# Two waves of loads, merged tables, single-pass mask matmuls, one bias row, late splits and more idle matmuls in a two-layer gated cross-attention and expert kernel

## The edit

- Nine small tables become two loads, `first` and `later`, and SP asks for the second half of wA, the rest of x, `later` and all big weights only when the first half of wA has landed. GpSimd asks for `sel` after the rotated queries instead of at the start.
- The mask is made on GpSimd and enters the score banks by four fp32r matmuls with `eye_r`, before the turns of x, instead of eight f32 ones after the query products.
- The values are taken as two matmuls on a doubled context behind the query products, without bias; bv @ Wo + bo is made once as one row, multiplied out once and added to x on VectorE.
- ScalarE splits three more weight units between the exponentials.
- In layer 0 GpSimd makes the last four `w_lo` and both `wa_lo` ahead of the first `h_lo`, not between them.
- Idle matmuls: 4 for 3 after `pass_a`, 8 for 4 before layer 1's experts and without the wait for `c_yd`, and one of 256 columns behind the turns of both expert stages.

```diff
+    return {"eye": eye, "sel": sel, "first": [rope, head_of, barred], "later": [vsel, tri0, tri1]}
...
+FIRST = {"cos_k": (0, 64), "sin_k": (64, 128), "cos_q": (128, 192), "sin_q": (192, 256), "head_of": (256, 260),
+         "barred": (260, 324), "cols": (324, 324 + len(COLS)), "pad": (324 + len(COLS), 340 + len(COLS))}
+LATER = {"vsel": (0, 64), "tri0": (64, 80), "tri1": (80, 144), "rw": (144, 144 + E0 + E1),
+         "kmask": (156, 156 + NB * NCTX // 4), "rows": (156 + NB * NCTX // 4, 156 + NB * NCTX // 4 + NROWS)}
+NFIRST, NLATER = FIRST["pad"][1], LATER["rows"][1]
...
             sp.dma_start(tiles_x[:, 1], rows_x[:, 1]).then_inc(xq_loaded, 16)
-            for at, loaded in ((0, wq_loaded), (2, wk_loaded), (4, wvo_loaded)):
-                sp.dma_start(wA[:, at:at + 2, :], ins["wA"][:, at:at + 2, :]).then_inc(loaded, 16)
-            sp.dma_start(rows[:, :], ins["rows"]).then_inc(rows_loaded, 16)
+            sp.dma_start(wA[:, 0:4, :], ins["wA"][:, 0:4, :]).then_inc(wqk_loaded, 16)
+            sp.wait_ge(wqk_loaded, 16)
+            sp.dma_start(wA[:, 4:6, :], ins["wA"][:, 4:6, :]).then_inc(wvo_loaded, 16)
+            sp.dma_start(line[:, 0:2 * P], ins["line"]).then_inc(line_loaded, 16)
             sp.dma_start(tiles_x[:, 0], rows_x[:, 0]).then_inc(xr_loaded, 16)
+            sp.dma_start(later[:, :], ins["later"]).then_inc(later_loaded, 16)
             for n, (at, width) in enumerate(W0_PIECES):
                 sp.dma_start(w0_raw[:, at:at + width], ins["w0"][:, at:at + width]).then_inc(w0_loaded[n], 16)
-            for dst, name in ((kmask[:, :, :], "kmask"), (wo1[:, :, :], "wo1")):
-                sp.dma_start(dst, ins[name]).then_inc(late_loaded, 16)
+            sp.dma_start(wo1[:, :, :], ins["wo1"]).then_inc(late_loaded, 16)
             for n, (at, width) in enumerate(WA_PIECES):
...
-            pool.dma_start(sel[:, :], ins["sel"]).then_inc(sel_loaded, 16)
-            pool.wait_ge(rw_loaded, 16)
+            pool.wait_ge(first_loaded, 16)
+            pool.tensor_copy(barred[:, :], pad).then_inc(pool_own, 1)
+            pool.wait_ge(pool_own, 1)
+            pool.tensor_tensor(barred[:, :], barred[:, :], C("barred"), ALU.add).then_inc(pool_own, 1)
+            pool.wait_ge(pool_own, 2)
+            pool.tensor_scalar(mneg[:, :], barred[:, :], 1.0, BARRED, ALU.min, ALU.mult).then_inc(a_barred, 1)
+            pool.wait_ge(eye_loaded, 16)
+            pool.tensor_copy(eye_r[:, :], eye[:, :]).then_inc(a_eye_r, 1)
+            pool.wait_ge(later_loaded, 16)
             for r0, c0, n in ((0, 0, E0), (2 * E0, E0, E1)):
                 pool.tensor_copy(rw_r[:, r0:r0 + n], rw[:, c0:c0 + n]).then_inc(pool_own, 1)
-            pool.wait_ge(pool_own, 2)
+            pool.wait_ge(pool_own, 4)
             for r0, c0, n in ((0, 0, E0), (2 * E0, E0, E1)):
                 ins_ = pool.tensor_tensor(rw_r[:, r0 + n:r0 + 2 * n], rw[:, c0:c0 + n],
                                           rw_r[:, r0:r0 + n].bitcast(F32), ALU.subtract)
             ins_.then_inc(rw_ready, 1)
             pool.wait_ge(a_q, 1)
+            pool.dma_start(sel[:, :], ins["sel"]).then_inc(sel_loaded, 16)
             for u in range(W0_EARLY):
                 if u == 5:
                     pool.wait_ge(c_chi, 1)
@@ -494,13 +507,12 @@
             for u in range(W0_EARLY, W0_EARLY + W0_NEXT):
                 w0_lo_part(u)
             pool.wait_ge(S_OF[L0.name].gates, 1)
-            h_low(L0, 0)
-            for u in range(1, L0.units):
-                if W0_EARLY + W0_NEXT + u // 2 < L0.units and u % 2:
-                    w0_lo_part(W0_EARLY + W0_NEXT + u // 2)
+            for u in range(W0_EARLY + W0_NEXT, L0.units):
+                w0_lo_part(u)
+            for n in range(len(WA_PIECES)):
+                wa_lo_part(n)
+            for u in range(L0.units):
                 h_low(L0, u)
...
-            def keep_clock_up(n, spare=wo1[:, :, :]):
+            def keep_clock_up(n, spare=wo1[:, :, :], to=0, parts=4):
 
                 for _ in range(n):
-                    pe.matmul(bank[0][:, :], eye[:, :], spare.rearrange("p a b -> p (a b)"), start=True, stop=True)
+                    pe.matmul(bank[to][:, 0:parts * P], eye[:, :], spare[:, 0:parts, :].rearrange("p a b -> p (a b)"),
+                              start=True, stop=True)
 
             def pass_a():
-                bo, bv, ones = (line[0:1, k * P:(k + 1) * P] for k in range(3))
-
+                bo, ones = line[:, 2 * P:3 * P], line[:, P:2 * P]
+                zeros = g2[:, :, :].bitcast(F32)
+
+                pe.wait_ge(a_zero, 1)
                 pe.wait_ge(ctxT_loaded, 16)
-                pe.wait_ge(wk_loaded, 16)
+                pe.wait_ge(wqk_loaded, 16)
                 pe.matmul(bank[6][:, 0:CTX], wA[:, 2, :], ctxT[:, :], start=True, stop=True)
                 pe.matmul(bank[6][:, CTX:2 * CTX], wA[:, 3, :], ctxT[:, :], start=True, stop=True).then_inc(a_k, 1)
-
-                pe.wait_ge(eye_loaded, 16)
+                pe.wait_ge(a_barred, 1)
+                pe.wait_ge(a_eye_r, 1)
+                for g in range(4):
+                    pe.matmul(bank[1 + g][:, 0:256], eye_r[:, :], mneg[:, :].unsqueeze(1).to_broadcast([P, 4, NCTX]),
+                              start=True, stop=False, skip_group_check=True)
+
                 pe.wait_ge(a_xq, 1)
                 for b in range(NB):
                     mm = pe.transpose(bank[0][:, b * P:(b + 1) * P], xn[:, 2 * b + 1, :], eye[:, :])
                 mm.then_inc(a_t, 1)
 
-                pe.wait_ge(line_loaded, 16)
-                pe.wait_ge(wvo_loaded, 16)
-                for b in range(NB):
-                    for d in range(2):
-                        to = bank[7][64 * d:64 * d + 64, b * P:(b + 1) * P]
-                        pe.matmul(to, ctxT[:, b * NCTX:(b + 1) * NCTX], wA[:, 4, :], start=True, stop=False)
-                        mm = pe.matmul(to, ones[:, 0:NCTX], bv, start=False, stop=True)
-                mm.then_inc(a_vp, 1)
-
-                pe.wait_ge(wq_loaded, 16)
                 pe.wait_ge(a_xqT, 1)
                 qin = xqT[:, :, :].rearrange("p a b -> p (a b)")
                 pe.matmul(bank[0][:, 256:384], wA[:, 0, :], qin, start=True, stop=True)
                 pe.matmul(bank[0][:, 384:512], wA[:, 1, :], qin, start=True, stop=True).then_inc(a_qp, 1)
 
-                pe.wait_ge(a_barred, 1)
-                for g in range(4):
-                    for b in range(NB):
-                        half = slice(64 * b, 64 * b + 64)
-                        pe.matmul(bank[1 + g][half, 0:256], eye[half, half],
-                                  mneg[half, :].unsqueeze(1).to_broadcast([64, 4, NCTX]), start=True, stop=False,
-                                  skip_group_check=True)
+                pe.wait_ge(wvo_loaded, 16)
+                pe.wait_ge(a_ctxdup, 1)
...
+                pe.matmul(bank[5][0:1, 128:256], col("bv"), wA[:, 5, :], start=True, stop=True).then_inc(a_bv, 1)
                 pe.wait_ge(a_mctx, 1)
-                pe.matmul(bank[5][:, 0:NB], wA[:, 4, :], mctx[:, :], start=True, stop=True).then_inc(a_mean, 1)
+                pe.matmul(bank[0][:, 0:NB], wA[:, 4, :], mctx[:, :], start=True, stop=True).then_inc(a_mean, 1)
                 pe.wait_ge(c_cn, 1)
                 pe.transpose(bank[6][:, 256:256 + CTX], ctxr[:, :], eye[:, :]).then_inc(c_ct, 1)
-
                 pe.wait_ge(a_om, 1)
                 for b in range(NB):
-                    to = bank[0][:, b * P:(b + 1) * P]
-                    pe.matmul(to, om_rows[:, b, :], wA[:, 5, :], start=True, stop=False)
-                    mm = pe.matmul(to, ones, bo, start=False, stop=True)
-                mm.then_inc(a_early, 1)
+                    pe.matmul(bank[0][:, b * P:(b + 1) * P], om_rows[:, b, :], wA[:, 5, :], start=True, stop=True)
+                pe.wait_ge(a_line, 1)
+                pe.matmul(bank[0][:, 256:384], ones, bo, start=True, stop=True).then_inc(a_bias, 1)
                 pe.wait_ge(c_c32, 1)
                 for g in range(4):
                     pe.wait_ge(a_exp, g + 1)
...
+                pe.wait_ge(later_loaded, 16)
                 pe.wait_ge(a_vbd, 1)
                 pe.wait_ge(a_sm, 4)
                 for k, done in ((0, a_pT0), (1, a_pT1)):
@@ -603,13 +612,10 @@
                                 mm = pe.matmul(bank[1][32 * i:32 * i + 32, 64 * b:64 * b + 64], vbd[:, 4 * b + i, o, :],
                                                pT[:, 2 * i + o, 64 * b:64 * b + 64], start=(o == 0), stop=(o == 1))
                 mm.then_inc(a_pv, 1)
+                pe.wait_ge(a_ou, 1)
+                pe.wait_ge(a_oT, 1)
                 for b in range(NB):
-                    to = bank[2][:, b * P:(b + 1) * P]
-                    pe.matmul(to, ones, bo, start=True, stop=False)
-                    if b == 0:
-                        pe.wait_ge(a_ou, 1)
-                        pe.wait_ge(a_oT, 1)
```

(119 more changed lines are left out.)

10 lines of the change are left out of this document (2 added, 8 removed).

## What the kernel has to compute

```python
q = x_q @ Wq + bq
k = x_kv @ Wk + bk
v = x_kv @ Wv + bv
...
q = q * dp_scale
q = _rope(q)
k = _rope(k)
attn = jnp.einsum('bhic,bhjc->bhij', q, k)
neg = -jnp.finfo(attn.dtype).max
attn = jnp.where(pad_mask[:, None, None, :], neg, attn)
...
attn = jnp.where(causal, neg, attn)
attn = jax.nn.softmax(attn, axis=-1)
o = jnp.einsum('bhij,bhjc->bhic', attn, v)
...
return o @ Wo + bo
```

```python
logits = xf @ router_w + router_b
probs = jax.nn.softmax(logits, axis=-1)
top_p, top_i = jax.lax.top_k(probs, K)
...
h = jax.nn.silu(jnp.einsum('td,edf->etf', xf, w1)) * jnp.einsum('td,edf->etf', xf, w3)
expert_out = jnp.einsum('etf,efd->etd', h, w2)
out = jnp.einsum('te,etd->td', gates, expert_out)
```

## Baseline

| | before |
|---|---|
| time, median of 2 (range) | 239.53 us (238.65 to 240.41) |
| profiled execution: time, span of the slowest core | 237.7 us, 235.9 us |
| spans of the eight cores | 233.6 to 235.9 us |
| busy: TensorE, VectorE, ScalarE, GpSimd | 194.0, 142.4, 129.0, 119.4 us |
| chain that ended last: TensorE, VectorE, GpSimd, ScalarE, DMA | 51%, 14%, 12%, 10%, 4% |
| h_lo on GpSimd, x40 | 51.4 us, 1292 ns each |
| w_lo on GpSimd, x40 | 39.4 us, 1005 ns each |
| mean granted TensorE clock, slowest core | 0.946 |

### One profiled run, no edit

How to read it: one execution, slowest core, us unless ns; L and a number is a source line. 1 busy time by engine, 2 the same in 40 slices (tenths; PEclk the granted TensorE clock), 3 DMA queues, 4 the chain that set the end, 5 groups by cost and what they waited for, 6 DMA issues and landing times.

```text
span 235.9 us, 3077 instructions; the slowest of 8 cores (233.6 to 235.9 us)
## 1 busy us (share of the span) xinstructions
PE 194.0 (82%) x943; PEld 134.4 (57%) x943; DVE 142.4 (60%) x410; ACT 129.0 (55%) x274; POOL 119.4 (51%) x125
## 2 busy tenths in 40 slices
PE   0099895998999769787796899956689999999992
PEld 0055663876688454354453556634277788888861
DVE  4133853767456437494799665697747765665641
ACT  1013764589697523786995886850036454455440
POOL 1015373019999930020896998970002656555551
PEclk9999798599999967999999999999967999999998
DMA  6999996000000000000000000000000000000001
GB/s 130 288 298 316 342 305 248 3 1 0 3 0 0 1 0 1 0 3 1 0 0 3 0 0 0 4 0 0 0 3 0 0 0 1 4 0 0 0 3 44
DMA packets 5714, 11.82 MB, mean 50 GB/s; under 512 B 1089, under 2 KB 3138, under 8 KB 5570
## 3 DMA queue, kind: packets, MB, share of 16 engines
q1 hardware_dynamic: 4544, 9.98, 13.1%
q0 software_dynamic: 144, 1.18, 2.0%
q10 hardware_dynamic: 1010, 0.46, 0.7%
HBM read 11.36 MB, written 0.26 MB: 49 GB/s over the span
## 4 chain that ended last, share of the span: by engine, by line
PE 51%; DVE 14%; POOL 12%; ACT 10%; issue 6%; DMA 4%; POOLq 1%; SPq 0%; DVEq 0%; ACTq 0%
PE bank L654 19%; POOL h_lo L458 7%; PE bank L663 6%; DVE sc L1296 4%; DMA wA<-in_wA 4%; POOL w_lo L445 3%; ACT sc L987 3%; PE bank L781 2%; PE bank L750 2%; PE bank L713 2%; PE bank L721 2%; PE bank L526 2%; PE bank L561 2%; PE bank L765 2%; PE bank L691 1%
## 5 line engine op out<-in xcount | busy, mean ns | idle before, releaser
L458 POOL TENSOR_TENSOR h_lo<-h,h_hi 128x512 fp32r<-128x512 f32 (+1 forms) x40 | 51.4, 1292 | 55.5 <-ACT h_hi L912 55.5
L445 POOL TENSOR_TENSOR w_lo<-w_raw,w_hi 128x384 fp32r<-128x384 f32 (+1 forms) x40 | 39.4, 1005 | 11.6 <-DVE qT L1130 4.6
L1220 DVE TENSOR_TENSOR h<-act_t,bank 128x512 f32<-128x512 f32 (+1 forms) x38 | 26.1, 688 | 27.2 <-ACT act_t L903 27.2
L903 ACT ACTIVATE act_t<-bank 128x512 f32<-128x512 f32 (+1 forms) x40 | 23.9, 597 | 29.8 <-PE bank L654 29.8
L654 PE MATMUL bank<-xs_hi,w_hi 128*128 128x512 f32 (+1 forms) x80 | 33.6, 420 | 1.4 <-ACT xs_hi L915 1.4
L654 PE MATMUL bank<-xs_lo,w_hi 128*128 128x512 f32 (+1 forms) x80 | 33.5, 423 | 0.0
L654 PE MATMUL bank<-xs_hi,w_lo 128*128 128x512 f32 (+1 forms) x80 | 33.2, 415 | 0.0
L466 POOL TENSOR_TENSOR sc<-sc,small 128x320 f32<-128x320 f32 x32 | 22.3, 723 | 12.6 <-DVE small L1307 12.0
L1231 DVE TENSOR_TENSOR h<-h,bank 128x512 f32<-128x512 f32 (+1 forms) x38 | 25.8, 687 | 3.3
L912 ACT CAST h_hi<-h 128x512 fp32r<-128x512 f32 (+1 forms) x40 | 24.3, 614 | 3.4 <-DVE h L1220 2.2
L987 ACT ACTIVATE sc<-sc,small,rqb 128x320 f32<-128x320 f32 x32 | 20.7, 648 | 8.7 <-DVE small L1300 8.6
(11 more groups left out here) (212 smaller groups left out, 325.5 us busy)
## 6 DMA issues: line engine op xcount, KB each, us to landing
w_raw<-in_w SPq DMA_DIRECT2D x7, 576.0 KB, 17.3
w_raw<-in_w SPq DMA_DIRECT2D x8, 384.0 KB, 14.3
sel<-in_sel POOLq DMA_DIRECT2D x1, 1152.0 KB, 9.9
wa_raw<-in_wa SPq DMA_DIRECT2D x2, 384.0 KB, 14.8
w_raw<-in_w SPq DMA_DIRECT2D x1, 573.0 KB, 19.6
wA<-in_wA SPq DMA_DIRECT2D x3, 128.0 KB, 9.6
x_res<-in_x SPq DMA_DIRECT2D x2, 128.0 KB, 6.8
wo<-in_wo SPq DMA_DIRECT2D x1, 256.0 KB, 14.4
```

Of the source, the lines that this page charges most:

```text
L445: return pool.tensor_tensor(lo[:, at:at + width], raw[:, at:at + width], hi[:, at:at + width].bitcast(F32), ALU.subtract)
L458: pool.tensor_tensor(h_lo[0:w, u % HS_BUFS, :], h32[0:w, u % H_BUFS, :], h_hi[0:w, u % HS_BUFS, :].bitcast(F32), ALU.subtract).then_inc(S. ...
L903: act.activation(act_t[0:w, u % 2, :], bank[A_BANKS[u % 2]][0:w, :], ACT.Silu).then_inc(S.silu, 1)
L1220: ins_ = dve.tensor_tensor(h, a, b, ALU.mult)
```

## A guess before measuring

The start was taken as bound by loads, then TensorE, and layer 0 by GpSimd. Start -8.5, layer 0 -2 and clock -0.5 sum to -11 us, so 228.5 us; likeliest 229, range 224.5 to 235.

## Timing with the edit

New time over old: 0.9549, so faster.

| | before | after |
|---|---|---|
| time, median | 239.12 us (237.77 to 240.41, 10 runs) | 228.32 us (227.44 to 229.96, 11 runs) |
| ratio, 95% interval | 1 | 0.9549 (0.9511 to 0.9587) |
| profiled execution: time, span | 237.7 us, 235.9 us | 229.96 us, 228.2 us |
| busy: TensorE, VectorE, ScalarE, GpSimd | 194.0, 142.4, 129.0, 119.4 us | 189.3, 142.4, 129.7, 120.6 us |
| chain: TensorE, VectorE, ScalarE, GpSimd, DMA | 51, 14, 10, 12, 4% | 50, 17, 10, 9, 6% |

The account below looks back on a forecast made before the run.

Parts of the forecast that it names:

- Start, 8.5 us forecast: Before layer 0: earlier loads, value and mask matmuls off the chain and cheaper bias, less late weights, save 8.5 us.
- The loads were to land 5.5 us sooner: At the start: fetching some 0.75 MB first, at 206 GB/s plus about 2 us latency, lands near 6 us.
- For the matmuls 4 us were forecast: At the start: moved values and smaller mask save about 4 us more, as VectorE's key and query work then bounds it.
- the terms given, 4.9 and 3 less 3: At the start: 4.9 and about 3 us of matmuls leave the chain; VectorE's own work is some 3 us.
- for the bias 0.5: At the start: the bias matmuls give half a microsecond.
- 1.5 us back, as layer 0's weights land behind the first wave: At the start: ScalarE's splits wait for layer 0's late weights between the exponentials, costing 1.5 us.
- Layer 0's experts, 3 us less and 1 back: Layer 0: 7.7 us of GpSimd's splits move earlier, TensorE then bounds it; 3 us saved, a clock fall may cost 1.
- Clock at the start of layer 1's experts, 0.5 us: In 171:181: idle matmuls mend a clock of 0.66, but routing ends at nearly the same time, so only 0.5 us saved.
- The way to the other side, 238 us: Late weights hold splits and exponentials up 5 us; idle before the first h_lo drops the clock, losing 3 us; slower 0.02.

## Afterwards

### Why the prediction came out right in the sum and wrong in one of its stages

The main cause of the gain is the start: on the median core layer 0's experts begin at 30.05 us instead of 38.95. Of this, the two waves of loads hold the larger half: with all loads asked for at once again, `sel` among them, the changed kernel took 232.6 us for 228.3 and started these experts at 35.2 us. The mask and value matmuls hold nearly the rest: with them in their old form and place it took 232.3 us and started at 34.5. The idle matmuls are worth 2.5 us of time (230.8 us without the new ones). The order of GpSimd's splits is worth 0.4 us, inside the scatter (228.7 us with the old one). These four sum to 11.1 us, and the whole was 10.8; each was taken out of the changed kernel, so that they need not add up to the difference from the old one. The bias row and the merging of the tables were not run by themselves.

Stage by stage, as means of the eight cores, forecast against measured: start 8.5 and 8.8 us less, layer 0's experts 2 and 0.4, layer 1's attention 0 and 0.7, layer 1's experts 0.5 and 0.4; in all 11 and 10.4, and 10.8 in the time.

- *Start, 8.5 us forecast.* 8.9 measured on the median core. Its pieces hold. The loads were to land 5.5 us sooner and to give 1.5 back, so 4.0 net, against 4.2 (the waves alone in the old kernel) and 5.15 (taken out of the new one); the first matmul started 5.3 us sooner on the slowest cores (6.16 us for 11.46). For the matmuls 4 us were forecast (the terms given, 4.9 and 3 less 3, make 4.9) against 4.4, and for the bias 0.5, which no run took alone. The story of the loads was half right. In the old kernel wA was the load that TensorE waited for; in the new one wA, now one transfer near the head of its queue, lands 3.5 us after issue even without the waves, and what they protect is the small tables on ScalarE's queue, 4.8 us to landing with them and 11.4 without. Whether the big weights behind SP's wait or GpSimd's `sel` of 1.2 MB held the tables up is open, as both were always moved together.
- *1.5 us back, as layer 0's weights land behind the first wave.* ScalarE waits 3.38 us for them on the slowest core, and the rows of the uniform part come between 14.7 and 18.2 us from core to core, at 16.9 on the median. They could have come at about 15.5 (an estimate: TensorE's results for them stood at 14.9 on the median core, and ScalarE takes some 0.6 us from there). The size is right for the middle, but the spread was not seen: it sets which core is slowest, and the slowest core is the metric.
- *Layer 0's experts, 3 us less and 1 back.* This step failed. It moved 7.7 us of GpSimd's splits ahead of the first h_lo and counted on 3 us, as it took GpSimd, 32.5 of 36 us busy, for the limit. TensorE, at 31.3 us of 36, was as near to its own: its matmuls' waits for h_lo came to 4.02 us in the whole stage, 2.9 of them at the end, beside splits for layer 1 that the change did not touch. The new order removed 1.1 us of them, 0.53 of that ahead of the first h_lo, and put one wait of 2.26 us there (3.4 was forecast), and behind that wait the clock fell on five of eight cores. Filled with idle matmuls, the wait left no fall and the stage took 44.8 to 45.1 us on every core instead of 46.3 to 46.6 on five. So of the forecast 3 us 0.65 is there at full clock (44.8 us against 45.45 with the old order), and the fall takes 1.5 where it comes. What the mean of the cores gained in this stage, 0.4 us, is of another origin: the old kernel's three long cores (47.2 to 47.4 us), whose clock fell early in the stage (0.77 to 0.83 in 42:56, 1.00 on the others), are gone.
- *Clock at the start of layer 1's experts, 0.5 us.* Against the old kernel the size is right, 0.4 us on the mean, but by luck: the forecast was read from one core whose clock had fallen to 0.66, and this stage fell on three of eight. That the routing ends at nearly the same time at either clock is refuted: the stage takes 60.45 us at full clock and 61.66 with the fall. In the changed kernel the idle matmuls are worth more, 2.5 us, as without them all eight cores fall there: 1.2 us by the medians. The rest is less clear: the start was 0.65 us longer, and layer 0's experts and layer 1's attention 0.2 and 0.3; the clock fell at the start of layer 0's experts on four cores.
- *Layer 1's attention, not in the sum.* It became 0.7 us shorter on the mean. That goes with the clock at its start: in 80:90 it was at 0.66 to 0.71 on the five cores of the old kernel that took 84.9 to 85.5 us and at 0.83 on the three that took 84.4 or 84.5; in the new one, where the stage begins at 73.7 to 78.5 us, it was nowhere under 0.83 in 70:80 and 80:90. Which part of the change does it is not shown.
- *The way to the other side, 238 us.* Its terms do not make it: 228.5 and 5 and 3 are 236.5. ScalarE's wait for the weights came to 3.38 us on the slowest core and the fall cost 1.5 us.

The miss of 1.6 us in layer 0's experts was thus made up by 0.7 us in a stage that the forecast left out, 0.3 in the start, and 0.4 more in the time than in the mean of the cores. That the sum came out within 0.2 us is luck.

### What to carry to other kernels

Before a load is called late because of its size, look at what was asked for beside it on the other queues: a wait ahead of the big transfers brought 4.2 us of the start in the old kernel, whose small loads stayed as they were. An engine that is busy 90% of a stage need not bound it; add up the waits that the next engine has for it, place by place, and see which of them a new order removes. One longer wait of TensorE can cost more than several short ones of the same sum, as the clock may fall behind it.

### What the runs showed of the hardware

- A 175 KB load on ScalarE's queue, asked for at 1.7 us, landed after 11.4 us when 10 MB on SP's queue and 1.2 MB on GpSimd's were asked for without a wait, and after 4.8 us when most of these were held back; 256 KB near the head of SP's queue took 3.5 and 4.8 us.
- The clock fell behind a single wait of 2.26 us on five of eight cores and not on three, at the same place of the same program; with 0.54 us left of that wait it fell on none. Behind the same wait it fell on three cores in the kernel with one wave and on one in the kernel with the old mask and value matmuls. At the start of layer 1's experts, waits of 1.82 and 0.67 us, the same on every core, brought it down on three cores of the old kernel and on all eight of the new one with the old idle matmuls. It can thus not be read from one core.
- In the profiles of two kernels, the one with the filled wait and the one with the old mask and value matmuls, TensorE's clock was at 0.69 to 0.84 over some 10 us within layer 1's attention, on two cores each; these cores took 0.6 to 3.2 us longer in that stage than the median. With one wave, one core was at 0.83 over 10 us there and took 1.4 us longer. No cause was found.
